# A decoder layer with 64 routed experts: the experts' row loads issued by ScalarE instead of SyncE

### What is the reference?

```python
# per expert: I = 176, H = 256
def _mlp(x, gw, uw, dw):
    return jax.nn.silu(x @ gw.T) * (x @ uw.T) @ dw.T
...
x = _layernorm(x + attn(x))
x = _layernorm(x + xattn(x, ctx, seg))
rw = _route(x, gate_w, gate_bias)              # top 8 of 64, weights normalised
expert_out = jax.vmap(lambda gw_, uw_, dw_: _mlp(x, gw_, uw_, dw_))(Wg, Wu, Wd)
routed = jnp.einsum('eth,te->th', expert_out, rw)
x = _layernorm(x + routed + _mlp(x, Sg, Su, Sd))
```

### Which lines change?

The loop on SyncE now only waits for the transposes of blocks 1 and 3 and loads weights. ScalarE loads the rows of its table, waits for `dv_tk` and issues the row loads on its own DMA queue: those of blocks 0 and 1 between the silu of that pair and the evictions of the other, those of blocks 2 and 3 after the results of that pair. A new semaphore, `rows_done`, tells ScalarE that the sorted rows are all written.

```diff
--- before.py
+++ after.py
@@ -278,7 +278,7 @@
                    "ac_set ac_k ac_g ac_e ac_qT ac_v ac_mean ac_den ac_rec ac_n ac_x1T ac_qc ac_x1 ac_ex ac_cT ac_x2T ac_el ac_st "
                    "ac_shT ac_own "
                    "dv_set dv_z dv_f dv_bd dv_rec dv_oT dv_mv1 dv_x1p dv_x1 dv_ttr dv_L dv_A dv_p1 dv_c dv_x2p dv_mv2 dv_x2 "
-                   "dv_parts dv_sel dv_stg dv_slot dv_sh dv_acc dv_end "
+                   "dv_parts rows_done dv_sel dv_stg dv_slot dv_sh dv_acc dv_end "
                    "held st_tab st_acc sc_all po_set po_xb po_rope po_mask po_D po_r1 po_p2 po_r2").split()
         sm = {s: sem(s) for s in COUNTED + ["dv_chain", "po_own"]}
 
@@ -463,20 +463,13 @@
             quads = quads_of(sp)
             sp.wait_ge(disp, 16 * B * NT * TOPK + 16)
 
-            def load_rows(us, q, row):
-                for u in us:
-                    first = value(sp, row[2 * u], E * RG - P)
-                    sp.wait_ge(me["pe_xT"][u], q + CREDIT)
+            sp.sem_inc(sm["rows_done"], 1)
+
+            with sp.Fori(0, quads + 1) as q:
+                row = step_row(sp, "step", q, QW)
+                for u in (1, 3):
+                    sp.wait_ge(me["pe_xT"][u], q + (CREDIT + (1 if u < 2 else 0)))
                     hold()
-                    sp.wait_ge(me["dv_tk"][u], q + CREDIT)
-                    hold()
-                    sp.dma_start(xg[u][:], rows[bass.ds(first, P), :]).then_inc(me["xg_ld"][u], 16)
-
-            load_rows((0, 1), 0, step_row(sp, "first", 0, UB))
-            with sp.Fori(0, quads + 1) as q:
-                row = step_row(sp, "step", q, QW + UB)
-                load_rows((2, 3), q, row)
-                load_rows((0, 1), q + 1, row[QW:])
 
                 e0, e1 = (value(sp, r, E) & (2 * E - 1) for r in row[2 * UB:2 * UB + 2])
                 with sp.If(e0 < e1):
@@ -490,9 +483,6 @@
                                      a_in["wd"][bass.ds(e, 1)].rearrange("o p k c -> p (o k) c")).then_inc(w_ld, 16)
 
 
-            for u in range(UB):
-                sp.wait_ge(me["xg_ld"][u], (quads + (2 if u < 2 else 1)) * 16)
-                hold()
             sp.wait_ge(sm["sc_all"], 1 + CREDIT)
             o_v = a_in["out"].rearrange("b (t p) c -> b p t c", p=P)
 
@@ -1172,18 +1162,37 @@
                     act.wait_ge(me["sc"][u], q * 16 + 16)
                     f(ye[u][:], bank[6 + u % 2][:, 0:C], ACT.Copy, scale=tw[u][:, 1:2]).then_inc(me["ac_y"][u], 1)
 
+            def load_rows(us, q, row):
+                for u in us:
+                    first = value(act, row[2 * u], E * RG - P)
+                    act.wait_ge(me["dv_tk"][u], q + CREDIT)
+                    act.sem_inc(sm["held"], 1)
+                    nc.scalar.dma_start(xg[u][:], rows[bass.ds(first, P), :]).then_inc(me["xg_ld"][u], 16)
+
             act.wait_ge(sm["dv_end"], 2 + CREDIT)
             f(sg[0][:, 0:1], m512[:, 0:1], ACT.Silu).then_inc(sm["ac_own"], 1)
+            act.wait_ge(sm["rows_done"], 1 + CREDIT)
+            row = step_row(act, "first", 0, 2 * UB)
+            load_rows(range(UB), 0, row)
+            row = step_row(act, "second", 1, 2 * UB)
             rows_T((0, 1), 0)
+            load_rows((0, 1), 1, row)
             silu((0, 1), 0)
             rows_T((2, 3), 0)
+            load_rows((2, 3), 1, row)
             with act.Fori(0, quads) as q:
                 silu((2, 3), q)
                 rows_T((0, 1), q + 1)
                 results((0, 1), q)
                 silu((0, 1), q + 1)
+                row = step_row(act, "step", q + 2, 2 * UB)
+                load_rows((0, 1), q + 2, row)
                 rows_T((2, 3), q + 1)
                 results((2, 3), q)
+                load_rows((2, 3), q + 2, row)
+            for u in range(UB):
+                act.wait_ge(me["xg_ld"][u], quads * 16 + 32)
+                act.sem_inc(sm["held"], 1)
 
 
             for i, (b, ts) in enumerate(LAST):
```

### Where does the old version spend its time?

How to read it: one execution, slowest core, us unless ns; L and a number is a source line. 1 busy time by engine, 2 the same in 40 slices (tenths; PEclk the granted TensorE clock), 3 DMA queues, 4 the chain that set the end, 5 groups by cost and what they waited for, 6 DMA issues and landing times.

```text
span 981.2 us, 16907 instructions
## 1 busy us (share of the span) xinstructions
PE 821.2 (84%) x3643; PEld 576.3 (59%) x3644; DVE 523.0 (53%) x2625; ACT 296.3 (30%) x763; POOL 536.4 (55%) x511
## 2 busy tenths in 40 slices
PE   5869789897989498587739999999999998999950
PEld 2544466555655465265427777776677775777730
DVE  2255775697679858876614433333334333333336
ACT  2332132213221221101114444443344442444413
POOL 1430086477737773863745656665565665566634
PEclk9979898998999699877769999999999998999985
DMA  9669612241213127720345789988789897688667
GB/s 242 156 167 274 226 33 75 85 154 44 84 57 134 47 66 262 236 93 18 128 132 104 136 189 218 227 190 183 186 182 208 172 201 176 133 168 183 116 149 257
DMA packets 109616, 149.38 MB, mean 152 GB/s; under 512 B 14272, under 2 KB 89001, under 8 KB 109385
## 3 DMA queue, kind: packets, MB, share of 16 engines
q1 hardware_dynamic: 78025, 102.36, 36.0%
q0 software_dynamic: 30976, 46.09, 24.3%
q10 hardware_dynamic: 576, 0.52, 0.2%
HBM read 83.94 MB, written 64.99 MB: 152 GB/s over the span
## 4 chain that ended last, share of the span: by engine, by line
PE 49%; issue 15%; DVE 13%; POOL 12%; DMA 5%; SPq 3%; ACT 1%; ACTq 0%; DVEq 0%; POOLq 0%
PE bank L894 16%; PE bank L914 12%; POOL expert_rows L1782 8%; PE bank L685 4%; PE bank L887 3%; PE bank L907 3%; DMA xg<-expert_rows 3%; PE bank L568 3%; DVE p L1311 2%; POOL p L1773 2%; PE bank L677 1%; DMA acc<-ye,tw 1%; PE bank L627 1%; PE bank L701 1%; DVE cl L1354 1%
## 5 line engine op out<-in xcount | busy, mean ns | idle before, releaser
L1829 POOL DMA_INDIRECT acc<-ye,tw x164 | 254.8, 1554 | 186.5 <-ACT ye L1173 117.5
L894 PE MATMUL bank<-wgu,xgT 128*128 x672 | 216.7, 466 | 0.0
L1782 POOL DMA_INDIRECT expert_rows<-stg,slot x128 | 125.1, 977 | 99.4 <-DVE slot L1428 61.1
L914 PE MATMUL bank<-wd,hT 88*128 x656 | 158.3, 385 | 0.0
L894 PEld LDWEIGHTS bank<-wgu,xgT 128*128 128x128 f32 x672 | 123.6, 194 | 55.2 <-issue 3.1
L914 PEld LDWEIGHTS bank<-wd,hT 88*128 88x128 f32 x656 | 119.6, 192 | 13.5
L1613 DVE TENSOR_TENSOR hh<-sg,bank 128x176 f32<-128x176 f32 x166 | 56.0, 337 | 131.6 <-ACT sg L1166 131.6
L1618 DVE COPY hT<-bank 88x256 f32<-88x256 f32 x166 | 62.7, 415 | 104.3 <-PE bank L907 104.1
L1311 DVE CUSTOM_DVE_ANT_0 p<-bank,dj 128x128 f32<-128x128 f32 x512 | 109.8, 287 | 7.6 <-PE bank L656 5.2
L1166 ACT ACTIVATE sg<-bank 128x176 f32<-128x176 f32 x166 | 52.6, 317 | 170.8 <-PE bank L894 170.8
L1173 ACT ACTIVATE ye<-bank,tw 128x256 f32<-128x256 f32 x164 | 77.4, 473 | 72.4 <-PE bank L914 37.0
(11 more groups left out here) (245 smaller groups left out, 1080.7 us busy)
## 6 DMA issues: line engine op xcount, KB each, us to landing
xg<-expert_rows SPq DMA_DIRECT2D x170, 160.5 KB, 2.9
wgu<-in_wgu SPq DMA_DIRECT2D x48, 352.0 KB
expert_rows<-pad SPq DMA_DIRECT2D x1, 10272.0 KB, 43.6
wd<-in_wd SPq DMA_DIRECT2D x48, 176.0 KB
wgu<-in_wgu SPq DMA_DIRECT2D x1, 5632.0 KB
acc<-zero SPq DMA_DIRECT2D x2, 2048.0 KB, 35.1
key_table<-kcs SPq DMA_DIRECT2D x12, 256.0 KB
wd<-in_wd SPq DMA_DIRECT2D x1, 2816.0 KB
```

The costliest lines, as they stand in the source:

```text
L894: last = mm(bank[u % 2][:, 0:2 * I_R], xgT[u][:, k, :], wgu[:, place[u], k, :].rearrange("p o i -> p (o i)"), start=(k == 0), stop=(k == K ...
L914: last = mm(bank[6 + u % 2][:, 0:C], hT[u % 2][:, i, :], wd[:, place[u], i, :].rearrange("p o c -> p (o c)"), start=(i == 0), stop=(i == 1))
L1782: g.indirect_dma_start(rows, bass.IndirectOffsetOnAxis(ap=slot[:, t, i:i + 1], axis=0), stg[:, t, :], None).then_inc(disp, 16)
L1829: g.indirect_dma_start(acc_all, bass.IndirectOffsetOnAxis(ap=tw[u][:, 0:1].bitcast(I32), axis=0), ye[u][:], None, compute_op=ALU.add).then ...
```

### How long did it take before?

| | |
|---|---|
| Time, median of 3 runs | 979.5 us (978.45 to 983.06) |
| The profiled execution | 983.03 us, its span 981.2 us |
| TensorE busy (matmuls) | 821.2 us, 84% of the span |
| VectorE, ScalarE, GpSimd busy | 523.0, 296.3, 536.4 us |
| Mean granted TensorE clock | 0.915 of full speed |
| Row loads `xg<-expert_rows` | 170 of 160.5 KB, 2.9 us from issue to landing (median) |

### What was expected?

The prediction took TensorE to bound the experts' stage, with some 19 us lost mostly to the rows' DMA. It summed 979.5 - 15 (row waits) + 4 (late evictions) = 968.5 us, range 956 to 986 us.

### Did it help?

Run time went up by 1.7%.

| | before | changed |
|---|---|---|
| Time, median of 6 runs | 979.31 us | 997.03 us (993.05 to 1000.67) |
| Ratio to before | | 1.0172, 95% interval 1.0146 to 1.0198 |
| The profiled execution | 983.03 us | 996.06 us, its span 994.2 us |

The change costs 1.7%, about 17 us. The two profiled executions are 13 us apart, since that of before was above its median. In their traces the experts' first transposes start 2.5 us later, 1.8 us of which stand in the trace before ScalarE's new work begins. From there to the last transposes the changed kernel takes about 9 us more; the rest follows behind.

The account below looks back on a forecast made before the run.

Parts of the forecast that it names:

- The lead: ScalarE issues row loads about half a quad, 5 us, ahead of the transposes, which covers the median landing of 2.9 us.
- The gain: Experts' stage: TensorE's weight loads stood idle 23.6 us for the rows' DMA; 15 us of the time come back.
- the 19 us that the prediction had missing: Experts' stage: 76 half-quad steps take 397 us, against 378 us at the unstalled pace, so some 19 us are lost.
- The queue: Long row landings, up to 6.0 us, are loads behind a burst of weights in SyncE's queue; a separate queue avoids this.
- ScalarE's price: Register load and two issues between silu and evictions start evictions 1.2 us later, just fitting; 4 us added over the stage.
- The slower case that I named: ScalarE issue costs about twice SyncE's, evictions cost 12 to 20 us, half the row waits stay: 988 us; slower 0.22.

### Why was the prediction wrong: the loads leave too late, and what they wait for is no queue?

The prediction was 968.5 us, faster by 1.1%; the kernel became slower by 1.7%. The main cause is the place of the issue in ScalarE's program. Blocks 0 and 1 get their rows only after the pair's silu and a register load, 3.58 us ahead of the transposes in place of 5.94 us. With the same loads, on the same queue, issued one place earlier (ahead of that silu), the kernel took 970.75 us, 0.6% faster than the unchanged kernel.

In the kernel before, the pair's second silu ends at 782.51 us, and the next transposes of blocks 0 and 1 begin 4.16 us later with this weight load:

```profile
786.67 0.14 PEld L887 LDWEIGHTS bank<-ident,xg 128*128 128x128 f32 x1
```

- **The lead. The prediction had ScalarE issue the loads half a quad, 5 us, ahead of the transposes and held that against a median landing. This step failed first.** The lead was 3.58 us. Even from the end of the silu it would have been 4.16 us and not 5. And the issue comes only behind a register load (0.94 us in the chain of waits), 0.95 us after that end; with transposes that are 0.36 us late themselves, some 3.6 us are left. And a median is not what must be covered: rows of blocks 0 and 1 took 3.4 us in the median and up to 7.7 us. With the evictions put right and the loads nearly as late as in the change (3.84 us), the kernel still took 988.48 us; with the loads early it took 970.75 us. By the ratios to before (1.0116 and 0.994) that is 1.8%, or 17 us, for lateness. In the traces of these two kernels it is 12.5 us more of waits for rows (21.8 and 9.3 us) and some 17 us at half the clock behind such waits, where the kernel with the early loads had none.
- **The gain. The prediction read 23.6 us of waits for rows out of the trace and counted on 15 us back.** The 23.6 us add up TensorE's weight loads and its matmuls, which wait for the same rows. The weight loads alone waited 13.8 us, less than the 15 us. Besides, the granted clock was 0.50 of full speed for some 14 us behind these waits, by estimate about 7 us lost; together that is about the 19 us that the prediction had missing. With the loads issued ahead of the silu the waits fell to 9.3 us and the clock stayed at 1.00.
- **The queue. The prediction took the long landings for loads behind a burst of weights in one queue, which a queue of their own would end. The mechanism was wrong.** On their own queue, with no weight load ahead of them in it, rows still took up to 7.7 us to land. Without the loop's weight loads none took over 3.6 us, and of the waits behind the first rows 0.2 us stayed. So the rows compete with weights in flight, whichever queue they are in. The Trainium skill says in "DMA: Bandwidth & Descriptors", section "Issuing engines are not separate DMA queues", that transfers that different engines start run on the same 16 DMA engines and interleave, and that a second issuing engine saves only sequencer time. The traces agree: the longest landing is 7.7 us with the weights, 3.6 us without.
- **ScalarE's price. The prediction had the evictions start 1.2 us later and just fit, at 4 us in all. The size was off.** I took the register load at 0.53 us, from the gap around VectorE's; VectorE's own load took 0.599 us in the median in that trace, longer than the gap. On ScalarE it took 0.814 us, and the gap between silu and evictions was 1.92 us. TensorE then waited 0.36 us in a quad without a wait for rows, which took 10.21 us, not 9.95 us. With the weights taken out, where nothing else disturbs, this is by estimate 10.7 us over 41 quads. The changed kernel and the one without work in that gap, its loads nearly as late, lie only 0.6%, some 5.5 us, apart; that the rest hides behind the waits for rows is likely, since the second kernel waited 21.8 us for rows and the changed one 19.8 us, but no run shows it alone. The Trainium skill, "DMA: Bandwidth & Descriptors", section "Latency and other measured facts", gives about 0.6 us as the floor of such a load. Here the shortest on ScalarE took 0.552 us, a little under it, and it is the 0.814 us of this place that counted.
- **The slower case that I named came true for another reason.** I gave it 988 us if an issue cost twice as much on ScalarE, while contention for the DMA engines left half of the waits for rows. An issue cost 0.339 us, as on SyncE (0.333 us). The register load was larger than I took it, the lead was shorter, and the waits for rows were not halved but rose from 13.8 to 19.8 us.
- **What held:** the price on ScalarE lies where I put it, between that silu and those evictions. The register load moved ahead of the silu, and nothing else, brought the kernel to 981.94 us. And rows on ScalarE's queue can gain: with a lead of 5.95 us, as long as before, the kernel was 0.6% faster than before. Behind the first rows TensorE's waits for blocks 2 and 3 fell from 13.8 to 0.4 us: their lead, down to 4.3 us before where SyncE was busy with weights, no longer dropped below 5.8 us. Those for blocks 0 and 1 rose from nothing to 8.8 us, as rows still meet weights in flight.

How the cost divides exactly is not settled: two estimates put the late evictions at 5.5 us and at 10.7 us. In the two profiled executions the experts' stage grew by 9.2 us from the first to the last transposes; TensorE's weight loads waited 6.0 us longer for rows and 7.1 us for evictions, for which they had not waited before, and the time at half the clock fell from some 14 to some 10 us.

### What carries over to other kernels?

Here another issuing engine changed when the row loads start; it did not take them out of the way of the weights. Follow each load from its place in the new program to its first use, with every register load and wait in between, and hold that lead against the longest landings, not the median. On an engine that stands in the loop's chain, put register loads and issues where its next product is wanted last; here one move of two lines was worth 2.3%. Measure a wait of every turn also where the larger, rarer waits are gone: there it showed 10.7 us by estimate, in the full kernel 5.5 us. And look at the granted clock behind a wait before pricing the wait by its length.

### What did the runs show of the hardware?

The same load of eight registers took 0.814 us in the median on ScalarE right behind the silu and 0.557 us where ScalarE issues earlier, between the results and the silu (the register loads of the kernel that issues the two loads ahead of the silu, in ns):

```profile
L340 ACTq TENSOR_LOAD <-tabs x43: 546/557/962, 501.8 to 921.5; - x43
```

Why it is longer behind the silu was not tried.

The longest quad of the stage, from one gate-and-up group of blocks 0 and 1 to the next, took 18.2 us in the kernel before and 16.9 us in the changed kernel, both where the weights of four experts were loaded in a row. Part of it is the clock: in the kernel before TensorE waited 4.60 us for rows there, and then the granted clock was 0.50 of full speed (1.2 GHz) from 828 to 834 us. With the loads issued ahead of the silu, on ScalarE's queue and with the same weights, the longest quad took 11.9 us and the clock stayed at 1.00; without the weight loads it took 10.4 us.
